# A two-layer graph attention kernel: another VectorE order in the second layer, and one ScalarE pass for the high half of the probabilities

## The diff under test

The two ScalarE passes `high_last` and `high_first` (768 columns each) become one `probs_high` of 1536 columns, with one semaphore `s_hi`; it waits for both halves of the exponentials. GpSimd's two `low` passes and the DMA transpose wait for it. In the second layer VectorE does the first six heads of the scores ahead of `qk_low(t, 1)` and `aggregate`, and `finish` after the last six heads.

```diff
@@ -267,12 +266,11 @@
                 sp.nop(nofuse=True)
                 sp.dma_start(rows_out[layer][at], y[:, k % RING, :]).then_inc(s_store[k % RING], DMA)
 
-            def turn_probs(k, part, first, last):
-
-                sp.wait_ge(first, k + 1)
-                sp.nop(nofuse=True)
-                sp.wait_ge(last, k + 1)
-                sp.nop(nofuse=True)
+            def turn_probs(k, part, *ready):
+
+                for split in ready:
+                    sp.wait_ge(split, k + 1)
+                    sp.nop(nofuse=True)
                 if k >= 2:
 
                     sp.wait_ge(s_o, k - 1)
@@ -329,7 +327,7 @@
                 if layer_of(t - LOW) is not None:
                     turn_probs(t - LOW, 1, s_lo_first, s_lo_last)
                 if layer_of(t - EXP) is not None:
-                    turn_probs(t - EXP, 0, s_hi_first, s_hi_last)
+                    turn_probs(t - EXP, 0, s_hi)
 
             program(step)
             for n in range(RING):
@@ -407,13 +405,13 @@
 
             def low_first(k):
 
-                pool.wait_ge(s_hi_first, k + 1)
+                pool.wait_ge(s_hi, k + 1)
                 nc.gpsimd.tensor_tensor(probs[:, k % 2, 1, 0:SHIFTED], scores[:, k % RING, 0:SHIFTED],
                                         probs[:, k % 2, 0, 0:SHIFTED], ALU.subtract).then_inc(s_lo_first, 1)
 
             def low_last(k):
 
-                pool.wait_ge(s_hi_last, k + 1)
+                pool.wait_ge(s_hi, k + 1)
                 nc.gpsimd.tensor_tensor(probs[:, k % 2, 1, SHIFTED:HEADS], scores[:, k % RING, SHIFTED:HEADS],
                                         probs[:, k % 2, 0, SHIFTED:HEADS], ALU.subtract).then_inc(s_lo_last, 1)
 
@@ -563,20 +561,14 @@
                 t = scores[:, k % RING, 0:SHIFTED, :]
                 nc.scalar.activation(t, t, ACT.Exp, bias=log_scale[:, 0:1]).then_inc(s_exp_first, 1)
 
-            def high_last(k):
+            def probs_high(k):
 
                 act.wait_ge(s_exp_last, k + 1)
+                act.wait_ge(s_exp_first, k + 1)
                 if k >= 2:
 
                     act.wait_ge(s_probsT[k % 2], 2 * DMA * (k // 2))
-                nc.scalar.activation(probs[:, k % 2, 0, SHIFTED:HEADS], scores[:, k % RING, SHIFTED:HEADS, :], ACT.Copy) \
-                    .then_inc(s_hi_last, 1)
-
-            def high_first(k):
-
-                act.wait_ge(s_exp_first, k + 1)
-                nc.scalar.activation(probs[:, k % 2, 0, 0:SHIFTED], scores[:, k % RING, 0:SHIFTED, :], ACT.Copy) \
-                    .then_inc(s_hi_first, 1)
+                nc.scalar.activation(probs[:, k % 2, 0], scores[:, k % RING], ACT.Copy).then_inc(s_hi, 1)
 
             def attn_high(k):
 
@@ -639,8 +631,7 @@
                         exp_first(t - EXP)
                         exp_last(t - EXP)
                 if exps:
-                    high_last(t - EXP)
-                    high_first(t - EXP)
+                    probs_high(t - EXP)
 
             program(step)
 
@@ -888,17 +879,17 @@
                         attn_low(t - LATE)
                     if layer_of(t + STAT) is not None:
                         statistics(t + STAT)
+                    if scored:
+                        scores_free(k)
+                        scores_and_tops(k, 0, SHIFTED, s_top_first)
                     if layer_of(t) == 1:
                         qk_low(t, 1)
                     if layer_of(t + STAT) is not None:
                         aggregate(t + STAT)
                     if scored:
-                        scores_free(k)
-                        scores_and_tops(k, 0, SHIFTED, s_top_first)
+                        scores_and_tops(k, SHIFTED, HEADS, s_top_last)
                     if layer_of(t - OUT) == 1:
                         finish(t - OUT)
-                    if scored:
-                        scores_and_tops(k, SHIFTED, HEADS, s_top_last)
 
             program(step)
 
```

More of the change, by code:

```diff
@@ L160, in two_layers @@
         s_exp_last = sem("s_exp_last")
-        s_hi_first = sem("s_hi_first")
-        s_hi_last = sem("s_hi_last")
+        s_hi = sem("s_hi")
         s_lo_first = sem("s_lo_first")
```

## The program it belongs to

```python
h = jnp.maximum(_layernorm(x), 0.0)
# layer 0: adj masks the scores and is added, times beta
q, k, v = (split_heads(h @ W + b) for W, b in ((Wq, bq), (Wk, bk), (Wv, bv)))
scores = einsum('bhqd,bhkd->bhqk', q, k) / sqrt(32) + beta * adj
scores = where(adj > 0, scores, -9e15)
x = x + einsum('bhqk,bhkd->bhqd', softmax(scores), v)
h = jnp.maximum(_layernorm(x), 0.0)
# layer 1: adj + adj is the bias, and there is an output product
scores = einsum('bqhd,bkhd->bhqk', h @ Wq.T, h @ Wk.T) * 384 ** -0.5 + 2 * adj
x = x + einsum('bhqk,bkhd->bqhd', softmax(scores), h @ Wv.T + bv) @ Wo.T + bo
```

## Baseline

| | before |
|---|---|
| median of 3 runs | 1012.57 us |
| profiled execution | 1009.2 us, span 1007.5 us |
| PE busy | 943.3 us (94%) |
| POOL busy | 893.4 us (89%) |
| ACT busy | 871.3 us (86%) |
| DVE busy | 856.2 us (85%) |
| 150 to 250 us (first layer): PE, ACT, POOL, DVE | 99.7, 97.9, 94.3, 92.1 us of 100 |
| 650 to 750 us (second layer): PE, ACT, POOL, DVE | 98.6, 87.7, 92.3, 90.4 us of 100 |
| ACT L572, L578 (the two passes of the high half) | 128 each, 839 and 829 ns |

### One profiled run, no edit

One profiled execution on the slowest core, in us unless ns is written; L12 is line 12 of the kernel. 1 busy time (PEld: TensorE's weight loads), 2 busy tenths in 40 slices (PEclk: granted clock), 3 DMA queues, 4 the chain that ended last, 5 costly groups with the idle time before them and its releaser, 6 DMA issues.

```text
span 1007.5 us, 38534 instructions
## 1 busy us (share of the span) xinstructions
PE 943.3 (94%) x13696; PEld 620.2 (62%) x13696; DVE 856.2 (85%) x4428; ACT 871.3 (86%) x1865; POOL 893.4 (89%) x920
## 2 busy tenths in 40 slices
PE   5899999999999999998889999999999999999865
PEld 2456666666666666665556666666666666666532
DVE  5589999999989999987788988998989998888762
ACT  4599999999999999988888888888888888888761
POOL 3679999999999999989999999999999999999981
PEclk9899999999999999999999999999999999999977
DMA  9159999999999999998799999999999999998985
GB/s 305 39 103 180 190 191 196 200 191 185 196 189 189 186 202 188 185 182 163 152 180 181 184 174 193 184 186 178 179 187 191 185 177 180 167 163 156 160 176 115
DMA packets 510594, 179.00 MB, mean 178 GB/s; under 512 B 458306, under 2 KB 510404, under 8 KB 510404
## 3 DMA queue, kind: packets, MB, share of 16 engines
q1 hardware_dynamic: 510404, 176.56, 92.6%
HBM read 38.08 MB, written 25.17 MB: 63 GB/s over the span
## 4 chain that ended last, share of the span: by engine, by line
PE 38%; ACT 22%; POOL 14%; issue 13%; DVE 6%; DMA 6%; SPq 1%; DVEq 0%; POOLq 0%; ACTq 0%
PE ps_v L920 17%; PE ps_qk L920 11%; ACT scores L557 9%; DMA probsT<-probs 5%; PE ps_o L998 5%; ACT scores L564 5%; ACT probs L578 4%; POOL probs L411 4%; POOL probs L417 4%; POOL scores L398 3%; DVE vals L684 3%; PE ps_s L982 3%; ACT hT L521 2%; PE ps_turn L911 2%; POOL y L423 1%
## 5 line engine op out<-in xcount | busy, mean ns | idle before, releaser
L723 DVE CUSTOM_DVE_ANT_0 scores<-ps_s,bias 128x128 f32<-128x128 f32 x1536 | 342.1, 285 | 1.2 <-issue 0.8
L920 PE MATMUL ps_qk<-hT,w 128*128 128x512 f16 x1152 | 271.2, 381 | 0.0
L557 ACT ACTIVATE scores<-scores,log_top 128x128 f32<-128x128 f32 x768 | 237.3, 392 | 1.4 <-POOL log_top L405 0.2
L417 POOL TENSOR_TENSOR probs<-scores,probs 128x768 f16<-128x768 f32 x128 | 210.6, 1645 | 8.7 <-ACT probs L572 3.5
L411 POOL TENSOR_TENSOR probs<-scores,probs 128x768 f16<-128x768 f32 x128 | 211.1, 1650 | 5.5
L920 PE MATMUL ps_v<-w,hT 128*128 128x384 f16 x1152 | 211.1, 329 | 0.0
L398 POOL TENSOR_TENSOR scores<-scores,top 128x768 f32<-128x768 f32 x128 | 188.2, 1470 | 10.3 <-DVE top L723 10.0
L920 PEld LDWEIGHTS ps_qk<-hT,w 128*128 128x128 f16 x1152 | 113.3, 98 | 123.9 <-issue 2.8
L920 PE MATMUL ps_v<-hT,w 128*128 128x256 f16 x1116 | 142.9, 273 | 17.1 <-DVE vals L684 12.0
L920 PEld LDWEIGHTS ps_v<-w,hT 128*128 128x128 f16 x1152 | 113.5, 99 | 65.7 <-issue 2.7
L998 PE MATMUL ps_o<-vals,probsT 128*128 128x33 f16 x4608 | 137.5, 178 | 14.4 <-DMA probsT<-probs 13.0
(11 more groups left out here) (74 smaller groups left out, 1347.5 us busy)
## 6 DMA issues: line engine op xcount, KB each, us to landing
xin<-in_x_dram SPq DMA_DIRECT2D x64, 192.0 KB, 3.3
x<-y SPq DMA_DIRECT2D x64, 192.0 KB, 3.5
xin<-x SPq DMA_DIRECT2D x64, 192.0 KB, 3.1
out_dram<-y SPq DMA_DIRECT2D x64, 192.0 KB, 3.6
adj_in<-in_adj_dram SPq DMA_DIRECT2D x32, 256.0 KB, 3.8
probsT<-probs SPq DMA_TRANSPOSE x256
scores<-in_L_gnn_Wv_dram SPq DMA_DIRECT2D x2, 576.0 KB, 6.4
scores<-in_L_gnn_Wq_dram SPq DMA_DIRECT2D x2, 576.0 KB, 6.4
```

Of the source, the lines that this page charges most:

```text
L417: nc.gpsimd.tensor_tensor(probs[:, k % 2, 1, SHIFTED:HEADS], scores[:, k % RING, SHIFTED:HEADS], probs[:, k % 2, 0, SHIFTED:HEADS], ALU.su ...
L557: ins = nc.scalar.activation(t, t, ACT.Exp, bias=log_top[:, k % RING, j:j + 1])
L723: ins = nc.vector.tensor_tensor_reduce(scores[:, k % RING, h, :], ps_s[:, j, P * u:P * (u + 1)], bias[:, k // BG % 2, k % BG, :], SCALES[l ...
L920: ins = nc.tensor.matmul(dst, stationary(a, t), moving(b, t), start=(row is None and t == 0 and n == 0), stop=(t == KT - 1 and n == 2))
```

## A guess before measuring

In the second layer a new VectorE loop over `ps_qk`, longer than ScalarE's chain and TensorE's matmuls, was to bound the step. 1012.6 + 20.5 (loop) + 1 (first layer) = 1034 us, range 1016 to 1041.

## Timing with the edit

The kernel needs nearly the same time, 0.46% more.

The change makes the kernel slower by about half a per cent. Over 22 executions of each kernel the medians are 1009.59 us before and 1014.63 us after; the ratio of after to before is estimated as 1.0046, 95% interval 1.0033 to 1.0058 (the quotient of the two medians is 1.0050). The forecast was 1034 us, 1016 to 1041, that is 21.5 us or 2.1% more than the 1012.57 us that it started from.

A forecast was written before the change was run, and what follows sets the result against it.

The forecast's parts named there:

- The loop: Second layer: `finish` ends 0.35 to 0.45 us behind the start of `project(t, 0)`, which needs bank `ps_qk`, every step.
- Its length: Second layer: 4.68 us from projection to VectorE plus 3.73 for the rest closes a loop of 8.3 to 8.4 us.
- The number of steps: Second layer: `finish` and a following projection coexist in 54 steps, t = 74 to 127; 54 x 0.38 is +20.5 us.
- The merged pass saves next to nothing: ScalarE: the two halves already follow each other in 0.73 us, less than the 0.84 each shows as busy.
- low half the forecast let start later at no cost: GpSimd: `low_last` starts 0.6 us later, which it has room for in a longer period.
- The first layer: ScalarE's wait for `exp_first` to drain adds about 0.1 us a graph; 0 to 3 us, 1 as likely case.
- `qk_low(t, 1)`, now between the heads, just makes it: Second layer, VectorE: `qk_low(t, 1)`, 1.3 us later, still just makes `project_values`.
- The way to the other side: `finish` makes the projection, earlier tops relieve GpSimd; period 0.1 us less, kernel about 1008 us; faster 0.09, same 0.06.

## Review

### Why the forecast had the direction and not the size

**The main cause.** TensorE's first projection of a step writes the PSUM bank `ps_qk`, which `finish` of the step before must have read. With `finish` moved behind the last six heads, VectorE frees the bank after the projection could have started, and this closes a loop over TensorE, ScalarE and VectorE of 8.12 us, where the step took 7.98 before. Over steps 76 to 119 this costs 0.14 us each, and the kernel is 0.46% slower. With `finish` alone put back between the two groups of heads the step is 7.88 us and the kernel is 0.22% faster than before; with the merged pass and only `finish` moved, the step is 8.19 us and the kernel 1.13% slower. Of the two halves of the change the merged pass alone took 1005.66 us and the new order alone 1013.18, against 1010.23 before.

**The size.** The forecast was 21.5 us above the 1012.57 us that it started from; the ratio puts the change at 4.6 us. Of the 19.4 us between 1034 and 1014.63 some 3 us are the starting value, which in 22 executions is 1009.59, and the rest is the change, most of it the excess of the loop over the step.

**The loop: right.** The forecast named the bank, the instruction that holds it and the way round by `qk_high(t, 0)`, `values_high`, `attn_high`, `attn_low` and `statistics`. The chain after runs that way: the first projection, `values_high`, `attn_high`, `attn_low`, `statistics`, the heads with `qk_low(t, 1)` between them, `finish`, the next projection. Before, the chain of the same stretch went over the exponentials, the two passes, `rows_high`, `values_low` and the second projection.

**Its length: wrong, and this is the step that failed.** The forecast made 8.41 us of it (4.68 from the projection to VectorE's first head, 3.73 from there to the end of `finish`, taken as the next projection), which is 0.43 us over 7.98, and multiplied 0.38 us a step. The loop is 8.12 us, an excess of 0.14. A small error of the length, 0.29 us or 3%, is two thirds of the 0.43. It has two parts:

- The 4.68 us was read from a step whose own bound was another. Before, `values_high` on ScalarE started 0.66 us after `qk_high(t, 0)`, because it waited for VectorE's `values_low`, which is on the loop of before and not on the new one. From the timeline before:

```profile
706.11 0.60 ACT L550 ACTIVATE qk<-ps_qk 128x512 f16<-128x512 f32 x1 [0.56 <-PE ps_qk L920]
...
706.19 0.55 DVE L684 TENSOR_TENSOR vals<-ps_v,v_row 128x384 f32<-128x384 f32 x1
...
706.77 0.53 ACT L534 ACTIVATE vals<-vals 128x384 f16<-128x384 f32 x1
```

  After, the projection and with it `qk_high(t, 0)` come later, VectorE's values are ready, and `values_high` follows 0.50 us behind. From the timeline after:

```profile
709.49 0.55 DVE L675 TENSOR_TENSOR vals<-ps_v,v_row 128x384 f32<-128x384 f32 x1
...
709.82 0.60 ACT L548 ACTIVATE qk<-ps_qk 128x512 f16<-128x512 f32 x1 [0.97 <-PE ps_qk L911]
...
710.32 0.52 ACT L532 ACTIVATE vals<-vals 128x384 f16<-128x384 f32 x1
```

  This wait is gone from the new loop: 4.51 us (707.68 to 712.19) in place of 4.68 (703.97 to 708.65).

- The six heads take 1.25 and 1.23 us in the new places and not 1.36 (that block ended with a wait of `finish`, 0.08 us, that the new place does not have), `qk_low(t, 1)` with `aggregate` 0.43 and not 0.45, and against this stands 0.15 us from the end of `finish` to the projection that the forecast left out: 1.25 + 0.43 + 1.23 + 0.55 + 0.15 = 3.61 in place of 3.73.

**The number of steps: wrong too.** The forecast multiplied by 54, t = 74 to 127. The layer's last graph has its statistics taken at t = 118, and without them the loop has 0.47 us less and stops being the longest: steps 120 to 123 take about 7.9 us again. 45 steps at 0.14 to 0.15 us are the 6.4 us that the trace loses from t = 74 to 119, where the forecast had 54 x 0.38 = 20.5. In steps 124 to 127 `finish` ends 0.15 us ahead of the projection again, and the step is 7.60 us where it was 7.48; these add 0.5 us.

**The merged pass saves next to nothing: wrong in the second layer.** The forecast took the 0.73 us between the starts of the two passes, less than the 0.84 each is recorded as busy, as a sign that nothing was left between them. But one pass in place of two is shorter. From the start of the first pass to what follows on ScalarE it was 1.48 us (703.00 to 704.48) and is 1.39 (706.39 to 707.78), so one instruction less is 0.09 us less. Before, and then after:

```profile
703.00 0.84 ACT L572 ACTIVATE probs<-scores 128x768 f16<-128x768 f32 x1
703.75 0.83 ACT L578 ACTIVATE probs<-scores 128x768 f16<-128x768 f32 x1
704.48 0.47 ACT L521 ACTIVATE hT<-ps_turn 128x384 f16<-128x384 f32 x1
...
706.39 1.48 ACT L571 ACTIVATE probs<-scores 128x1536 f16<-128x1536 f32 x1
707.78 0.47 ACT L519 ACTIVATE hT<-ps_turn 128x384 f16<-128x384 f32 x1
```

The Trainium skill, page "Perfetto Trace Analysis", section "Optimizing Scalar/DVE Operations", gives a data-access overhead of about 93 ns for each ScalarE instruction on SBUF, and says that larger operations help when the engine is saturated; the trace agrees, with 0.09 us. This is a gain where ScalarE sets the pace: the steps before the first `finish` go from 7.71 to 7.62 us, and with the merged pass alone the later ones go from 7.98 to 7.88 and the kernel from 1010.23 to 1005.66 us. In the whole change the loop over `ps_qk` covers it. GpSimd, whose low half the forecast let start later at no cost, waited 7.0 us in all for the pass where it had waited 3.5 us before; with the merged pass alone the kernel was faster even so. The waits after, 550 to 950 us (engine, line <- who; us in total, times, longest us), show ScalarE waiting instead:

```profile
ACT qk L548 <- PE ps_qk L911: 48.8, 49, 1.5
...
PE ps_qk L911 <- DVE y L784: 6.2, 40, 0.2
```

ScalarE waits 48.8 us for the projection, where it waited 31.4 us before in that stretch; the saving of 0.09 us a step is part of the difference, and the longer step another.

**The first layer: right as far as the traces tell.** The forecast was 0 to 3 us, because the merged pass has to wait for the end of `exp_first`, the exponentials of the first six heads, which the first of the two passes did not need. From the start of `exp_first` to `rows_high` ScalarE took 2.31 us before (306.38 to 308.69) and takes 2.40 after (307.38 to 309.78): 0.17 more until the pass starts, 0.08 less in it. TensorE sets that layer's pace (busy for 99.7 of the 100 us from 150 to 250, before and after), and at step t = 64 the kernel after is 0.32 us behind. That is less than traces differ: with the new order alone, which leaves the first layer as it was, the trace is 1.5 us ahead there.

**`qk_low(t, 1)`, now between the heads, just makes it: right.** The second projection's low half is written 1.3 us later in the whole change, and `project_values` waits for it. It ends 0.16 us ahead of that product's first matmul, where before it was 1.43 us, and TensorE has no gap there. With `finish` back between the heads and `qk_low(t, 1)` left late, the step is 7.88 us, as with the old order.

**The way to the other side.** The forecast held that the kernel could end faster if `finish` made the projection after all, with a step 0.1 us shorter, and put about 1008 us on it. The whole change did not do that: `finish` came too late. With `finish` put back between the heads, which is another kernel than the forecast spoke of, it did happen: 7.88 us a step, and 1007.0 us against 1010.23 before.

**What stays open.** The tail: from t = 127 to the end the kernel after gives back 2.1 us, and the one with the new order alone 1.6. Step t = 128 is short in the three kernels with `finish` behind all heads (4.91 to 5.14 us) and 5.59 or 5.60 in the three with `finish` between them, so that step goes with the place of `finish`; the rest of the tail does not, since with the merged pass and `finish` alone moved only 0.1 us comes back. The tail is also hard to compare, as TensorE's granted clock changes between 1.00 and 0.50 of full speed there in every trace (mean 0.71 over 951.7 to 1007.5 us before, 0.69 over 957.7 to 1012.5 us after). Single long steps stay open too: with `finish` back between the heads four steps took 8.3 to 8.6 us, each with TensorE waiting for the DMA transposes of the probabilities, and what made those late is not shown; with only `finish` moved seven steps took 8.44 to 8.56 us, and why is not shown.

### What to carry to other kernels

When an instruction that frees a buffer moves later, find who takes the buffer next, and close the loop from there back to the instruction that moved; each hop has to be read for what bounds it in the new order, since a hop that waited for the old bound gets shorter as soon as that bound is off the path. The price is the excess of the new loop over the present step, a difference of two large numbers: here an error of 3% in the loop was two thirds of the excess that it gave, so the range has to be drawn from the error of the loop and not from the excess. Two changes of which each shortens or lengthens another loop do not add: the longest loop decides, and it is worth timing each alone.

### What the runs showed of the hardware

One ScalarE pass of 1536 float32 columns to float16 occupies the engine for 1.39 us, two of 768 columns for 1.48: if a column costs the same in both, the pitch from instruction to instruction holds about 0.09 us that does not depend on the columns, although consecutive records overlap and no gap is seen between them. In the first layer `exp_first` is followed after 0.84 us by a pass that does not depend on it, and after 1.01 us by one that does (medians of 59 steps: 0.83 and 1.01); this reads as the price of waiting for the predecessor's result, though the width of the pass differs too. The hand over of a PSUM bank from VectorE to TensorE took 0.15 us from the end of the read to the first matmul, in all but one of the 46 steps of t = 74 to 119.
